# Weight splitting in half-size slices over two DMA queues, and softmax reciprocals on another engine

**Trace summary.** One profiled execution on the slowest core, in us unless ns is written; L12 is line 12 of the kernel. 1 busy time (PEld: TensorE's weight loads), 2 busy tenths in 40 slices (PEclk: granted clock), 3 DMA queues, 4 the chain that ended last, 5 costly groups with the idle time before them and its releaser, 6 DMA issues.

```text
span 4395.8 us, 71253 instructions; the slowest of 8 cores (4367.7 to 4395.8 us)
## 1 busy us (share of the span) xinstructions
PE 3431.3 (78%) x27248; PEld 2310.5 (53%) x27248; DVE 1210.5 (28%) x2618; ACT 1101.4 (25%) x2609; POOL 285.2 (6%) x412
## 2 busy tenths in 40 slices
PE   0037899996677899998677789998766698999777
PEld 0025555655455654665455555565555465565456
DVE  3423312223232221222413231222333232122331
ACT  2322212223223112223222221222222211222331
POOL 2311000001111000000201000000111100000110
PEclk6568986656888896666788898666788899665679
DMA  7661211001121211000112010100203110100021
GB/s 231 210 194 39 77 39 40 2 2 68 49 73 47 86 69 40 2 2 1 78 59 99 39 77 39 41 2 1 78 39 116 42 77 39 40 2 2 1 77 58
DMA packets 48767, 250.65 MB, mean 57 GB/s; under 512 B 12593, under 2 KB 28977, under 8 KB 43314
## 3 DMA queue, kind: packets, MB, share of 16 engines
q0 software_dynamic: 14720, 197.14, 11.5%
q1 hardware_dynamic: 33714, 48.96, 4.0%
HBM read 208.33 MB, written 37.75 MB: 56 GB/s over the span
## 4 chain that ended last, share of the span: by engine, by line
PE 69%; DVE 10%; DMA 10%; ACT 5%; issue 5%; POOL 1%; DVEq 0%; ACTq 0%; SPq 0%; POOLq 0%
PE gp L539 22%; PE sb L539 12%; PE sb L684 7%; PE pv L785 7%; PE misc L745 5%; PE sb L681 3%; PE misc L419 2%; PE sb L618 2%; DMA wsl<-sc_wfv 2%; PE gp L618 2%; PE misc L452 2%; DVE bfBl L443 2%; ACT bfBh L441 2%; PE bca L769 2%; DMA y<-X 2%
## 5 line engine op out<-in xcount | busy, mean ns | idle before, releaser
L539 PE MATMUL gp<-bfAh,wsl 128*128 128x280 bf16 x2048 | 388.1, 292 | 204.6 <-DMA wsl<-sc_wfr 127.5
L539 PE MATMUL gp<-bfAl,wsl 128*128 128x280 bf16 (+2 forms) x2048 | 539.2, 275 | 0.0
L539 PE MATMUL sb<-bfAh,wsl 128*128 128x280 bf16 x2048 | 384.9, 290 | 81.8 <-DMA wsl<-sc_wfv 52.9
L539 PE MATMUL sb<-bfAl,wsl 128*128 128x280 bf16 x1280 | 368.5, 288 | 0.0
L539 PEld LDWEIGHTS gp<-bfAh,wsl 128*128 128x128 bf16 x2048 | 204.2, 101 | 264.0 <-issue 213.9
L539 PE MATMUL gp<-T,wsl 128*128 128x256 bf16 (+2 forms) x2048 | 302.9, 262 | 15.1 <-DMA wsl<-sc_wq 10.8
L681 PE MATMUL sb<-msb,idt 128*128 128x128 bf16 x832 | 229.5, 276 | 93.9 <-DVE qbl L653 62.4
L539 PEld LDWEIGHTS sb<-bfAh,wsl 128*128 128x128 bf16 x2048 | 203.5, 100 | 138.8 <-issue 90.0
L539 PE MATMUL gp<-aeh,wsl 128*128 128x128 bf16 (+1 forms) x2560 | 235.1, 232 | 15.5 <-DVE ael L806 11.4
L539 PE MATMUL sb<-bfBh,wsl 128*128 128x280 bf16 x1024 | 195.8, 294 | 58.9 <-ACT katmp L565 58.9
L539 PE MATMUL gp<-bfBh,wsl 128*128 128x280 bf16 x1024 | 195.7, 294 | 58.9 <-ACT katmp L565 58.9
(11 more groups left out here) (182 smaller groups left out, 6415.1 us busy)
## 6 DMA issues: line engine op xcount, KB each, us to landing
wsl<-sc_wfr POOLq DMA_DIRECT2D x8, 4096.0 KB, 15.8
wsl<-sc_wfk POOLq DMA_DIRECT2D x8, 4096.0 KB, 16.7
wsl<-sc_wfv POOLq DMA_DIRECT2D x8, 4096.0 KB, 12.6
wsl<-sc_wak POOLq DMA_DIRECT2D x4, 4096.0 KB, 12.9
wsl<-sc_wav POOLq DMA_DIRECT2D x4, 4096.0 KB, 13.8
wsl<-sc_wq POOLq DMA_DIRECT2D x4, 4096.0 KB, 13.6
wsl<-sc_wo POOLq DMA_DIRECT2D x4, 4096.0 KB, 14.0
X<-x SPq DMA_DIRECT2D x8, 1120.0 KB, 5.8
```

The lines of the kernel that those rows point to most:

```text
L539: ins = t.matmul(out_ap, wap(slot, reg, ci, d0, dn), rhs, start=first, stop=(ci == NCH - 1 and j == 2))
```

**Old kernel.**

| what | value |
|---|---|
| two runs | 4397.6 and 4505.3 us, median 4451.4 us |
| the profiled execution | 4397.6 us |
| its span, slowest core | 4395.8 us |
| spans of the eight cores | 4367.7 to 4395.8 us |
| TensorE matmul busy | 3431.3 us (78%) |
| VectorE busy | 1210.5 us (28%) |
| ScalarE busy | 1101.4 us (25%) |
| GpSimd busy | 285.2 us (6%) |
| mean granted TensorE clock | 0.757 of full speed |
| first and last split of the opening phase start at | 18.9 and 264.1 us |
| TensorE, 600 to 1000 us (attention) | busy 378.3 of 400 us |
| one pair's two Ln and two Exp on ScalarE | 0.25 + 0.25 + 0.39 + 0.37 us |
| VectorE copy of 1x280 | 0.43 us |

**Task.**

```python
x = x + 0.5 * ffn(layernorm(x), W_r, W_k, W_v, mu_r, mu_k)
x = x + attn(layernorm(x), Wq, bq, Wk, bk, Wv, bv, Wo, bo)
x = x + 0.5 * ffn(layernorm(x), W_r, W_k, W_v, mu_r, mu_k)

def ffn(x, ...):                  # x_prev is x shifted by one position
    xr = mu_r * x + (1 - mu_r) * x_prev
    xk = mu_k * x + (1 - mu_k) * x_prev
    return sigmoid(xr @ W_r.T) * (square(relu(xk @ W_k.T)) @ W_v.T)

def attn(x, ...):                 # 16 heads of 64
    q, k, v = x @ Wq.T + bq, x @ Wk.T + bk, x @ Wv.T + bv
    # row i sees its chunk of 10 positions and the 25 positions before it
    return softmax(q @ k.T / 8 + mask) @ v @ Wo.T + bo
```

**Patch.** The staging buffers of the split become four of 512 columns instead of two of 1024, so each chunk is worked as two slices. The loads of the slices go alternately to SyncE's and to GpSimd's queue; the stores stay on GpSimd's. The reciprocal of the sums, which was exp(-ln(x)) in four ScalarE instructions per pair, becomes two reciprocal instructions on VectorE.

```diff
-    wstg = [nc.alloc_sbuf_tensor_at("wstg%d" % i, [128, 1024], F32, offset=_vthA + 4096 * i)
-            for i in range(2)]
+    wstg = [nc.alloc_sbuf_tensor_at("wstg%d" % i, [128, 512], F32, offset=_vthA + 2048 * i)
+            for i in range(4)]
...
-    def wsplit_chunk(w, ci):
-        wsb = wstg[ci % 2]
-        hib, lob = whib[ci % 2], wlob[ci % 2]
-        st("sync", lambda s, _w=w, _ci=ci, _d=wsb: s.dma_start(
-            out=_d[:, :], in_=w_d[_w][_ci * 128:(_ci + 1) * 128, :]),
-           w=sres, dma=True, note="Wld %s c%d" % (w, ci))
+    _wl_ctr = [0]
+
+    def wsplit_slice(w, si):
+        ci, dh = si // 2, si % 2
+        b = si % 4
+        wsb, hib, lob = wstg[b], whib[b], wlob[b]
+        c0 = ci * E + dh * 512
+        _wl_ctr[0] += 1
+        st("sync" if _wl_ctr[0] % 2 else "gpsimd",
+           lambda s, _w=w, _ci=ci, _dh=dh, _d=wsb: s.dma_start(
+            out=_d[:, :], in_=w_d[_w][_ci * 128:(_ci + 1) * 128, _dh * 512:(_dh + 1) * 512]),
+           w=sres, dma=True, note="Wld %s s%d" % (w, si))
         st("scalar", lambda s, _o=hib, _i=wsb: s.copy(out=_o[:, :], in_=_i[:, :]),
+           r=sres, w=hres_, note="Wsp hi %s s%d" % (w, si))
         st("vector", lambda v, _o=lob, _i=wsb, _h=hib:
            v.tensor_tensor(out=_o[:, :], in0=_i[:, :], in1=_h[:, :], op=ALU.subtract),
+           r=sres + hres_, w=lres, note="Wsp lo %s s%d" % (w, si))
+        st("gpsimd", lambda s, _w=w, _h=hib, _c0=c0: s.dma_start(
+            out=sc_d[_w][:, _c0:_c0 + 512], in_=_h[:, :]),
+           r=hres_, w=["sc_%s_%d" % (w, si)], dma=True, note="Wst %s h s%d" % (w, si))
+        st("gpsimd", lambda s, _w=w, _l=lob, _c0=c0: s.dma_start(
+            out=sc_d[_w][:, NCH * E + _c0:NCH * E + _c0 + 512], in_=_l[:, :]),
+           r=lres, w=["sc_%s_%d" % (w, 16 + si)], dma=True, note="Wst %s l s%d" % (w, si))
...
-        def rsln(s, _sz=sz, _rsb=rsb):
-            s.activation(out=_rsb[:, 0:_sz], in_=misc[0:1, 384:384 + _sz], func=AF.Ln)
-            return s.activation(out=_rsb[:, 128:128 + _sz], in_=misc[32:33, 384:384 + _sz], func=AF.Ln)
-        st("scalar", rsln, r=["misc", "consts"], w=["rs32_%d" % (pr % 2)], note=lbl + " rsln p%d" % pr)
-        def rsex(s, _sz=sz, _rsb=rsb):
-            s.activation(out=_rsb[:, 0:_sz], in_=_rsb[:, 0:_sz], func=AF.Exp,
-                         bias=0.0, scale=none1[0:1, :])
-            return s.activation(out=_rsb[:, 128:128 + _sz], in_=_rsb[:, 128:128 + _sz], func=AF.Exp,
-                                bias=0.0, scale=none1[0:1, :])
-        st("scalar", rsex, r=["rs32_%d" % (pr % 2), "consts"], w=["rs32_%d" % (pr % 2)],
-           note=lbl + " rsex p%d" % pr)
+        def rsev(v, _sz=sz, _rsb=rsb):
+            v.reciprocal(out=_rsb[:, 0:_sz], in_=misc[0:1, 384:384 + _sz])
+            return v.reciprocal(out=_rsb[:, 128:128 + _sz], in_=misc[32:33, 384:384 + _sz])
+        st("vector", rsev, r=["misc"], w=["rs32_%d" % (pr % 2)], note=lbl + " rs p%d" % pr)
```

More of the change, by code:

```diff
@@ L198, in build_nc @@
     _vtlA = nc.lookup_mloc(vtl).addr
-    wstg = [nc.alloc_sbuf_tensor_at("wstg%d" % i, [128, 1024], F32, offset=_vthA + 4096 * i)
-            for i in range(2)]
[L201 to L207, removed]
+    wstg = [nc.alloc_sbuf_tensor_at("wstg%d" % i, [128, 512], F32, offset=_vthA + 2048 * i)
+            for i in range(4)]
+    whib = [nc.alloc_sbuf_tensor_at("whib0", [128, 512], BF16, offset=_vthA + 8192),
+            nc.alloc_sbuf_tensor_at("whib1", [128, 512], BF16, offset=_vthA + 9216),
+            nc.alloc_sbuf_tensor_at("whib2", [128, 512], BF16, offset=_vtlA + 4096),
+            nc.alloc_sbuf_tensor_at("whib3", [128, 512], BF16, offset=_vtlA + 5120)]
+    wlob = [nc.alloc_sbuf_tensor_at("wlob%d" % i, [128, 512], BF16, offset=_vtlA + 6144 + 1024 * i)
+            for i in range(4)]
+    WSTG_R = [["wstg%d" % i, "vth%d" % i] for i in range(4)]
+    WHIB_R = [["whib0", "vth4"], ["whib1", "vth4"], ["whib2", "vtl2"], ["whib3", "vtl2"]]
+    WLOB_R = [["wlob0", "vtl3"], ["wlob1", "vtl3"], ["wlob2", "vtl4"], ["wlob3", "vtl4"]]
     bvs = nc.alloc_sbuf_tensor_at("bvs", [1, E], F32, offset=_vtlA)
@@ L217, in build_nc @@
     nb12 = A("nb12", [128, 1], F32)
-    none1 = A("none1", [1, 1], F32)
     PA = nc.alloc_psum_tensor
@@ L324, in init_v @@
         v.memset(nb12[:, :], -12.0)
-        v.memset(none1[:, :], -1.0)
         for t in gp + sb + pv + [misc, bca]:
@@ L344, in build_nc @@
        r=["bv32", "bvh"], w=["bvl"])
-    def wsplit_chunk(w, ci):
-        wsb = wstg[ci % 2]
-        hib, lob = whib[ci % 2], wlob[ci % 2]
-        sres, hres_, lres = WSTG_R[ci % 2], WHIB_R[ci % 2], WLOB_R[ci % 2]
-        st("sync", lambda s, _w=w, _ci=ci, _d=wsb: s.dma_start(
-            out=_d[:, :], in_=w_d[_w][_ci * 128:(_ci + 1) * 128, :]),
-           w=sres, dma=True, note="Wld %s c%d" % (w, ci))
+    _wl_ctr = [0]
[3 more added lines that the diff above has]
+        wsb, hib, lob = wstg[b], whib[b], wlob[b]
+        sres, hres_, lres = WSTG_R[b], WHIB_R[b], WLOB_R[b]
+        c0 = ci * E + dh * 512
[4 more added lines that the diff above has]
+           w=sres, dma=True, note="Wld %s s%d" % (w, si))
@@ L353, in wsplit_chunk @@
         st("scalar", lambda s, _o=hib, _i=wsb: s.copy(out=_o[:, :], in_=_i[:, :]),
-           r=sres, w=hres_, note="Wsp hi %s c%d" % (w, ci))
+           r=sres, w=hres_, note="Wsp hi %s s%d" % (w, si))
         st("vector", lambda v, _o=lob, _i=wsb, _h=hib:
            v.tensor_tensor(out=_o[:, :], in0=_i[:, :], in1=_h[:, :], op=ALU.subtract),
[L357 to L360, removed]
@@ L361, in wsplit_chunk @@
-        st("gpsimd", lambda s, _w=w, _l=lob, _ci=ci: s.dma_start(
-            out=sc_d[_w][:, NCH * E + _ci * E:NCH * E + (_ci + 1) * E], in_=_l[:, :]),
-           r=lres, w=["sc_%s_%d" % (w, 8 + ci)], dma=True, note="Wst %s l c%d" % (w, ci))
+           r=sres + hres_, w=lres, note="Wsp lo %s s%d" % (w, si))
+        st("gpsimd", lambda s, _w=w, _h=hib, _c0=c0: s.dma_start(
+            out=sc_d[_w][:, _c0:_c0 + 512], in_=_h[:, :]),
+           r=hres_, w=["sc_%s_%d" % (w, si)], dma=True, note="Wst %s h s%d" % (w, si))
@@ L365, in build_nc @@
+        st("gpsimd", lambda s, _w=w, _l=lob, _c0=c0: s.dma_start(
+            out=sc_d[_w][:, NCH * E + _c0:NCH * E + _c0 + 512], in_=_l[:, :]),
+           r=lres, w=["sc_%s_%d" % (w, 16 + si)], dma=True, note="Wst %s l s%d" % (w, si))
     phaseW_groups = []
     for w in WNAMES:
-        for ci in range(NCH):
-            phaseW_groups.append(capture(wsplit_chunk, w, ci))
+        for c in range(NCH):
+            phaseW_groups.append(capture(lambda _w=w, _c=c: (wsplit_slice(_w, 2 * _c),
+                                                            wsplit_slice(_w, 2 * _c + 1))))
@@ L377, in load_use @@
         st("gpsimd", lambda s, _w=w, _slot=slot: s.dma_start(out=_slot[:, :], in_=sc_d[_w]),
-           r=["sc_%s_%d" % (w, j) for j in range(16)],
+           r=["sc_%s_%d" % (w, j) for j in range(32)],
            w=[sname + "_hi", sname + "_lo"], dma=True, note="use-ld " + w)
```

**Forecast.** The prediction took the opening's weight split, slowed by GpSimd's serial load-and-store loop, to bound the change: 4397.6 + 190 (opening) + 10 (reciprocals in attention) = about 4600 us, range 4475 to 4720.

**Effect.** Run time went up by 5.3%.

The changed kernel takes 4641.4 us in the median of its runs. The ratio of its time to the kernel before is 1.0528, with a 95% interval of 1.0500 to 1.0556: slower by some 230 us. The profiled execution took 4640.8 us, its span is 4639.1 us on core 2, against 4395.8 us before, a difference of 243.3 us.

The account below looks back on a forecast made before the run.

Parts of the forecast that it names:

- That the opening is on the path: Opening, weight split: its 56 chunks are on the path that sets the end; TensorE waits 118.0 us for the first weights.
- The loop on GpSimd: Opening: loads behind stores on GpSimd's in-order queue make a serial loop of some 8 us per chunk, against 4.0 before.
- The deduction for the layer norm: Opening: +220 us cut to +190, since the woven-in layer norm already holds this phase up in places.
- Four buffers alone would shorten this ring.: Opening, staging buffers: halved pieces with four buffers alone would shorten the two-buffer ring of some 8 us for two chunks.
- the case that the loads were hidden: Opening: GpSimd's loads hidden by the other slots, two chunks take 5.5 us instead of 8, saving 70 us.
- The reciprocal: Attention: two reciprocals on VectorE cost several times a copy's 0.43 us, mostly fitting beside TensorE; +10 us.
- The way to the other side: Opening and attention: GpSimd's loads land in 3.5 us, hidden; saves 70 plus 30 us, 4300 us; faster by over 2%: 0.06.

**Why the prediction was right, and where it was not.**

The kernel is slower because in the opening phase, where the weights are split, every second load was put on GpSimd's queue behind the stores of the slice before. GpSimd works in order: behind each load it stands before the store of that slice until the slice has landed and been cast, and only behind four stores comes to the next load. Moving the loads one chunk earlier in the program, with the same queues and sizes (and with the reservation named below already separated in both kernels), took the end of the opening (where the first load of a split weight is issued) from 506.0 to 277.8 us and the profiled execution from 4641.4 to 4414.7 us. That is 227 us, nearly all of the 243 us that the change cost. SyncE's loads moved as well, but they were not what the split waited for: ScalarE's casts waited 388.3 us for GpSimd's loads in the changed kernel and 4.8 us for SyncE's.

**That the opening is on the path.** Right. It ended 240.0 us later than before, and the rest of the span took 4127.0 us before and 4130.3 us after. In all nine kernels that were timed the rest lies between 4119.9 and 4135.7 us, while the opening ends anywhere from 246.5 to 508.8 us.

**The loop on GpSimd.** The prediction had some 8.0 us per chunk, of which 4.94 from the load's issue to the cast. A loop read at 296.68 us takes 8.23: 4.58 to the cast, 1.16 to the first store, 2.49 over four stores to the next load. The median of the 55 loops between GpSimd's loads is 8.06. The mechanism and the size held. The terms inside were a little off in opposite directions: on the loop read, 0.36 us less up to the cast and 0.5 us more behind it, where the wait is for the cast alone and not for the subtraction, and four stores and not three issues follow.

**The deduction for the layer norm.** This step was wrong. The prediction took 4.0 us per chunk as the old rate, got +220 us, and cut that to +190 because the layer norm holds the phase up in places. From the first to the last cast the mean was (264.1 - 18.9) / 55 = 4.46 us per chunk before and is (506.4 - 18.4) / 55.5 = 8.79 after. Both rates are above their median loops, 4.0 and 8.06 (the old one is 97.40 - 81.33 = 16.07 us from the first to the fifth load; the 16.39 of the prediction includes the fifth load's own issue). The excess lies mostly in a few long loops, of 19.8 and 28.2 us in the changed kernel, in which ScalarE and VectorE work on the layer norm and the mixing behind it. The kernel before has the same pauses, so they are added to the slower loop and hide nothing of the difference: 4.33 x 55 = 238 us, which is what the opening lost. Without the deduction the sum would have been 4628 us; with it it came out at 4600 where 4641 us was measured.

**"Four buffers alone would shorten this ring."** Wrong for the buffers as they were written. With all loads on SyncE, but the half-size slices kept, the opening still ended at 435.0 us and the kernel took 4559.0 us. The program orders its steps by names that they read or reserve for writing. The new names give the two slices of a chunk one reservation for their output buffers (vth4 for whib0 and whib1, and so on), though the bytes are apart. So the second slice's cast waits for the landing of the first slice's store, a loop of 6.52 us per chunk. With the names separated besides, the opening ended at 246.5 us and the kernel took 4383.7 us, ratio 0.9962 [0.9941, 0.9984]. The prediction has no term for this wait. That its total came out in spite of it is luck: the longer loop on GpSimd covers the wait.

The two waits are not added. In the changed kernel the loop of 8.1 us through GpSimd contains the time that the store needs, so separating the names there changed nothing (opening to 506.0 from 508.8 us, 4641.4 us). Each wait alone makes a slow kernel: against the variant with neither, the opening is 188.5 us longer with the reservation alone, 259.5 us with GpSimd's order alone, and 262.3 us with both.

**The half size.** It decides how often the loop is paid. With every second whole-chunk load on GpSimd in the kernel before, one loop of 11.3 us in the median carries two chunks, the opening ends at 373.5 us and the kernel takes 4494.9 us, ratio 1.0224 [1.0201, 1.0248]. In the changed kernel a loop of about 8.1 us carries one. So taken in this order, about 105 of the 240 us come with the queue alone and another 135 with cutting the pieces in half behind it. Taken the other way, halving with all loads on SyncE and separate names makes the opening 22 us shorter, and GpSimd's order then costs 259.5 us: the two parts are not independent. Even with nothing in the way, halving has little to give: with the two waits gone the DMA engines were busy to a share of 0.94 between 30 and 100 us (0.84 before), and the opening became 22 us shorter, not the 70 us that the prediction gave for the case that the loads were hidden.

A landing took 5.2 us in the median for a whole chunk and 3.8 us for a half one, so half the bytes did not make half the time. The Trainium skill, page "DMA: Bandwidth & Descriptors", section "Anatomy of one DMA — SWDGE (gpsimd) path", gives a fixed cost of about 2.0 us and bytes over 436e3 besides; as an estimate by that page a slice of 256 KB would take 2.6 us. The loads that GpSimd issued in the changed kernel landed in 3.0 us at the least and 4.1 in the median, both above that, with stores in flight at the same time; the shortest landing of all, 2.6 us, is one of SyncE's.

**The reciprocal.** The prediction gave it +10 us, several times a copy's 0.43 us and still mostly off the path. Put alone into the kernel before, it gave 1.0017 [0.9983, 1.0050]: no difference that can be measured. In that kernel VectorE's busy time rose from 1210.5 to 1474.4 us and ScalarE's fell from 1101.4 to 916.5, and TensorE's waits in attention stayed (59.0 for 59.1 us before the broadcast, 31.5 us as before for the exponentials); one wait before the column sums grew from 4.5 to 14.1 us (12.1 in the changed kernel).

**The way to the other side.** It needed GpSimd's loads to land in 3.5 us and to be hidden. They landed in 4.1 in the median, but the queue's order, not their length, kept them from being hidden: moved one chunk earlier, they landed in 5.3 us, and the opening was 228 us shorter. Nor was there much to win: with both waits gone and all loads on SyncE the opening ended 22 us before the old one.

**What to carry to other kernels.**

A DMA issue waits on its engine like any instruction: when loads are moved to an engine that also issues stores, write down that engine's order and look for a load that stands behind a store which waits for the load before it. Put the loads ahead, as here by one chunk (two of the four buffers), or leave them on a queue that issues nothing that waits for them. When a buffer is cut into more pieces, give each piece its own name for the dependences, and test the parts separately: here the wait that was hidden behind a longer one showed in no row of ScalarE's waits until that one was gone.

**What the runs showed of the hardware.**

- A reciprocal on VectorE over one partition takes 0.939 us for 128 elements and 0.436 to 0.438 us at the least, for 48: (0.939 - 0.437) / 80 = 6.3 ns per further element. A copy of 280 elements of one partition takes 0.437 us whole, so at most 1.6 ns per element. The Trainium skill, page "VectorE: DVE Perf Modes", section "First, the fixed hardware budget", says that the reciprocal runs as an iterative divide with a repeat count of 8. The trace fits a dear operation, 6.3 ns per element against at most 1.6 for the copy; no run here shows the count itself.
- With all loads on SyncE, a store of a 128x512 bf16 slice, 128 KB, issued at 101.00 us landed 3.78 us later and freed its buffer for a cast at 105.02 us: 4.0 us for a transfer that is a quarter of the whole chunk's load, which lands in 5.2 us. Not every store is that slow: over the stores of high parts in that kernel the median was 2.5 us and the least 2.0. This one went out third, with two other stores issued in the 1.35 us ahead of it.
- Loads of the same size landed later when GpSimd issued them: 4.1 us in the median against SyncE's 3.5 for 256 KB in the changed kernel, 6.2 against 4.7 for 512 KB with whole chunks on both queues. GpSimd's go out right behind its stores, so the runs do not tell the queue from the company.
- GpSimd issued DMAs back to back every 0.53 to 0.55 us (295.60, 296.15 and 296.68 us in the changed kernel). With five issues per chunk, its load a chunk ahead, the opening still ended within 31 us of the variant in which SyncE issued all loads.
